# Attention: where the score maxima's matmuls ("leads") stand among the value matmuls

### What is the reference?

```python
xp = jnp.pad(x, ((0, 0), (p, p), (p, p), (0, 0)), mode='reflect')
q = _to_heads(_conv1x1(x, Wq, bq), N_HEADS)
k = _to_heads(_conv1x1(xp, Wk, bk), N_HEADS)
v = _to_heads(_conv1x1(xp, Wv, bv), N_HEADS)
energy = jnp.einsum('bhdq,bhdk->bhqk', q, k)
attn = jax.nn.softmax(energy, axis=-1)
out = jnp.einsum('bhdk,bhqk->bhdq', v, attn)
...
return gamma * out + x
```

### Which lines change?

In each group the leads are put at other places among the value pairs: one in front of the first pair, one behind it, one in front of the second, the rest behind it, instead of two in front of each pair. The number of matmuls, VectorE's order and all buffers stay as they are. In group 0 there is no value pair of the same step, and the order there stays the same.

```diff
@@ -755,9 +755,10 @@
                     js = lead_at[ahead][i] if ahead else range(0)
                     if i == 0 and n:
                         values(n - 1, KG, 0)
-                    leading(n + 2, js[:2])
+                    leading(n + 2, js[:1])
                     if i:
                         values(n, i - 1, 0)
+                    leading(n + 2, js[1:2])
                     if i == FOLD and n:
                         pe.wait_ge(hist_read, n + 1)
                         fold_heads(n - 1)
@@ -767,9 +768,10 @@
                         max_rows(n + 1)
                     if i == COUNT:
                         count_targets(n)
-                    leading(n + 2, js[2:])
+                    leading(n + 2, js[2:3])
                     if i:
                         values(n, i - 1, 1)
+                    leading(n + 2, js[3:])
                     if i + 1 < GROUPS:
                         scores(n, i + 1)
                     elif n + 1 < NIT:
```

### What did one profiled run look like?

The page is one execution under the profiler, slowest core; times in us unless marked ns, Lnnn a source line. Parts: engine busy times, 40 slices in busy tenths (PEclk is TensorE's granted clock), DMA queues, the critical chain, the costliest instruction groups (busy, mean ns, idle before and its releaser), DMA issues. The chain is left out here.

```text
span 5211.0 us, 65285 instructions
## 1 busy us (share of the span) xinstructions
PE 4489.2 (86%) x24854; PEld 1830.3 (35%) x24854; DVE 3351.5 (64%) x7417; ACT 1765.3 (34%) x2393; POOL 556.5 (11%) x572
## 2 busy tenths in 40 slices
PE   3546999999999999999999999999976655699999
PEld 1321222333322223333333333333323323466666
DVE  6886777666677666666666666666645551566664
ACT  2321333344433333443343444433431112233332
POOL 5330000000000000000000000000001002777200
PEclk7776999999999999999999999999987765899999
DMA  5323010210101101011011010110000001312000
GB/s 147 118 81 88 1 32 1 39 32 1 32 4 28 32 1 32 1 32 32 1 32 32 1 32 1 32 32 1 1 10 0 0 0 28 35 16 20 10 11 11
DMA packets 109325, 135.38 MB, mean 26 GB/s; under 512 B 49976, under 2 KB 93448, under 8 KB 106984
## 3 DMA queue, kind: packets, MB, share of 16 engines
q1 hardware_dynamic: 98248, 127.78, 9.7%
q0 software_dynamic: 10784, 3.63, 1.5%
HBM read 90.83 MB, written 40.53 MB: 25 GB/s over the span
## 5 line engine op out<-in xcount | busy, mean ns | idle before, releaser
L914 DVE TENSOR_REDUCE part<-ps_a 128x1 f32<-128x448 f32 x2800 | 1624.7, 619 | 1078.9 <-PE ps_a L674 1072.3
L635 ACT ACTIVATE prob<-ps_s 128x896 f32<-128x896 f32 x1344 | 1171.0, 915 | 1778.2 <-PE ps_s L718 1778.2
L743 PE MATMUL ps_o<-prob,vv 128*33 128x448 f32 (+1 forms) x5600 | 1409.4, 559 | 0.0
L674 PE MATMUL ps_a<-ka,qa 128*128 128x448 bf16 x2800 | 864.7, 367 | 192.4 <-DVE part L914 158.2
L715 PE MATMUL ps_s<-qf,kf 32*128 32x448 f32 (+1 forms) x5600 | 820.8, 599 | 1.9 <-ACT prob L635 1.9
L674 PEld LDWEIGHTS ps_a<-ka,qa 128*128 128x128 bf16 x2800 | 216.4, 99 | 1087.3 <-DVE part L914 645.1
L715 PEld LDWEIGHTS ps_s<-qf,kf 32*128 32x128 f32 (+1 forms) x5600 | 235.5, 185 | 528.1 <-issue 417.1
L1674 PE MATMUL ps_y<-we,hid 128*112 128x256 f32 x1792 | 395.6, 380 | 23.5 <-DVE xtok L1702 23.5
L1663 PE MATMUL ps_h<-xhT,we 128*128 128x448 f32 x896 | 348.2, 544 | 62.0 <-DMA bg<-in_ln_beta 54.4
L743 PEld LDWEIGHTS ps_o<-prob,vv 128*33 128x33 f32 (+1 forms) x5600 | 222.1, 109 | 460.5 <-issue 425.0
L1071 POOL MEMSET ident<- 128x128 f32 x1 | 0.2, 204 | 3468.9 <-POOLq L451 3468.9
(11 more groups left out here) (228 smaller groups left out, 3263.5 us busy)
## 6 DMA issues: line engine op xcount, KB each, us to landing
qf<-q_full SPq DMA_DIRECT2D x64, 392.0 KB, 10.3
qa<-q_parts SPq DMA_DIRECT2D x64, 196.0 KB, 3.8
ka<-k_parts SPq DMA_DIRECT2D x64, 196.0 KB, 5.6
raw<-in_edge SPq DMA_DIRECT2D x8, 1024.0 KB, 5.6
v_rows<-vrow SPq DMA_DIRECT2D x2, 3300.0 KB, 10.0
vv<-v_rows SPq DMA_DIRECT2D x16, 412.5 KB, 12.0
xtok<-in_x SPq DMA_DIRECT2D x2, 3136.0 KB, 22.3
q_full<-full SPq DMA_DIRECT2D x28, 224.0 KB, 2.3
```

The lines of the kernel that those rows point to most:

```text
L635: act.activation(prob[:, (n + i) % 2, at, :], ps_s[:, at, 0:CH], ACT.Exp).then_inc(prob_ok, 1)
L674: pe.matmul(ps_a[g % 2][0:w, 0:CH], qa[:, slot, q * P:q * P + w], ka[:, slot, kc * CH:(kc + 1) * CH], start=True, stop=True).then_inc(lead, 1)
L743: ins = pe.matmul(ps_o[o:o + VW, 0:CH], vv[0:r, slot, kt], prob[0:r, (n + i) % 2, g, :], start=(i == 0 and h == 0), stop=(i == KG) if half ...
L914: dve.tensor_reduce(part[0:w, m % 2, t, kc:kc + 1], ps_a[g % 2][0:w, 0:CH], AX.X, ALU.max)\
```

### What were the times without the change?

| what | value |
|---|---|
| median of three runs | 5218.48 us |
| profiled execution, time | 5212.77 us |
| profiled execution, span | 5211.0 us |
| PE busy | 4489.2 us, 86% of the span |
| PE weight loads (overlap PE) | 1830.3 us, 35% |
| DVE busy | 3351.5 us, 64% |
| ACT busy | 1765.3 us, 34% |
| leads, PE L674, 2800 | 864.7 us busy, 367 ns each, 192.4 us idle before them |
| maxima, DVE L914, 2800 | 1624.7 us busy, 619 ns each, 1078.9 us idle before them |
| values, PE L743 | 1409.4 us busy, no idle time before them |

### What was predicted before the run?

TensorE was taken to set the attention loop's time. Steps of four leads +7.6 us, groups of three +4.7 and steps with sorting and lists -8 made about +4 us: likeliest 5222 us, range 5195 to 5243.

### What happened to the run time?

Run time went up by 1.2%.

The changed kernel takes 5284.18 us (median of four runs, 5273.56 to 5287.42) against 5217.66 us before. The ratio is 1.0123 with a 95% interval of 1.0106 to 1.0141: slower by 66.5 us. The forecast was 5222 us, with a range up to 5243.

What follows compares the result with a forecast made beforehand.

Steps and rivals of the forecast that it cites:

- group 1 was counted as plain: Four plain groups in a step of four leads: 2 x 0.29 + 0.49 against 0.49 + 0.55, +0.04 us each.
- the long wait of 0.82 us: Group behind the one-hots, steps of four leads: the third lead's wait of 0.82 us stays.
- Steps of three leads: Some 47 steps, 2+1 visits becoming 1+2: they lose 0.10 us at the row maxima alone, +4.7 us in all.
- The price of an ordinary extra visit: Attention loop: an extra visit costs about 0.10 us, the removed wait gives 0.07 back; +0.04 us per plain group.
- The gain at the group behind the one-hots: Steps of four leads: the fourth lead goes behind a value pair of 0.88 us, so scores start 0.24 us earlier.
- The group with the row maxima: Steps of four leads: four single visits instead of two pairs that do not wait, +0.20 us.
- the steps with sorting and lists: There a late VectorE should hold up one lead instead of two in a row, estimated -8 us.
- The strongest case for the other side: Extra visits cost nothing and waits shrink: some 40 us faster, 5178 us; faster by over 0.2% was given 0.25.

### Why was the prediction wrong?

**The main cause.** The forecast was 5222 us, 4 us more than before; measured were 5284.18 us. A lead is a matmul whose result VectorE reduces to a score maximum. The fourth lead of group 1, now behind the second value pair, makes the work that stands behind it in VectorE's program, the one-hots, 0.6 us late. The third lead of the next group then waits 1.50 us instead of 0.82, and over the 4.2 us behind that wait TensorE's granted clock is 0.59 instead of 1.00. In the kernel before, moving that one lead and nothing else cost 82.6 us (5301.2 us against 5218.63). The change with group 1 left alone took 5164.91 us, 119 us less than the whole change (5284.18 us).

**What the clock cost and what the wait cost.** The whole change with the fold, eight small matmuls ahead of that wait, done twice over took 5222.25 us. That is 62 us less, although TensorE does more and the one-hots and the third lead come as late as in the changed kernel. With the wait partly filled, most steps keep the full clock. How the loss divides is seen in the last 60 steps that carry leads, in which VectorE neither sorts nor lists. They took 1840.7 us in the changed kernel, 1798.8 us with the repeated fold and 1756.9 us with group 1 in its old places. At full speed a step of four leads takes 31.03 us against 30.39 with group 1 in its old places, and a step of three 28.39 against 28.05; 34 x 0.64 + 26 x 0.34 = 31 us of the 84 are the later one-hots themselves, that is the longer wait and the extra visit. The other 53 us are the slower clock, of which the repeated fold gave 42 back, since 7 steps still fell. For the first 50 steps the loss is not divided.

**The step that failed: group 1 was counted as plain.** The sum gave each "plain" group of four leads 0.04 us for its extra visit, and took the long wait of 0.82 us as fixed. Both treat the place of a lead as a matter for TensorE alone, though the prediction itself put the waits down to VectorE's other work. VectorE's work too comes in the order of its program, and behind the four maxima of group 1 stand 3.6 us of one-hots (2.37 and 1.26 us). A lead that is issued one value pair later moves that whole block. The timeline before showed it: the one-hots began 0.17 us behind the scores, with only a short addition of 0.20 us between them and the fourth maximum. Steps of three leads suffer in the same way, though less: their second and third lead now come as a pair, and the wait grows from 0.54 to 0.96 us. They were to lose 0.10 us each and lost 0.25 (28.39 against 28.14).

**The clock was not in the sum at all.** The forecast held only durations at full speed. Behind the longer wait the value pair took 1.46 us instead of 0.88, a lead 0.48 instead of 0.29, the scores 1.98 instead of 1.15: 1.6 us more in one step. The lower of TensorE's two levels is 1.2 GHz and the upper 2.4; a mean of 0.59 is a stretch spent mostly at the lower. The Trainium skill, "TensorE: Matmul & The Clock Gate", section "What's actually happening", says that the clock is gated by how busy the array has been recently. The trace agrees, with 1.00 up to the end of the wait, 0.59 over the 4.2 us behind it and 1.00 again after that, and so does the filled wait, behind which 1.00 stays.

**What was right.** The price of an ordinary extra visit: with group 1 in its old places, a plain group took 3.99 us from lead to lead, before 3.94, +0.05 against the forecast +0.04. The gain at the group behind the one-hots: 5.77 us against 6.01 (from its first lead to the next group's), -0.24 as forecast. A visit costs 0.10 us beyond its matmuls (a single lead 0.29 us, a pair 0.49, so the second lead of a pair 0.20). The Trainium skill, "TensorEngine Tiling (Array Packing)", section "Key Properties", says that changing the tiling mode drains TensorE. The 0.10 us agree with that, though no run here took the drain by itself.

**What was mis-sized.** The group with the row maxima was to lose 0.20 us; it lost 0.02 (4.87 against 4.85 from lead to lead). And the steps with sorting and lists were to give 8 us: with group 1 in its old places, the first 15 steps alone gave 22.7 us (471.7 against 494.4). The kernel before had half-speed matmuls in 11 of these steps, this one in 3, and the time at the lower level fell from 48 to 17 us. Half of that difference, some 16 us, is an estimate of what the clock gave back; the rest is not taken apart. The strongest case for the other side, 5178 us by shorter waits, was thus nearer to what the change does outside group 1 (5164.91 us) than the forecast was, though not because a visit was free.

**What stays open.** The steps whose leads belong to a head's last chunk became 0.65 us shorter with group 1 in its old places (29.59 against 30.24), more than the other steps of four leads (30.39 against 30.48). The last leads of such a step are 64 wide instead of 128, and with group 1 in its old places a value pair's first matmul was seen to start 0.02 us behind such a lead, where it starts 0.29 us behind a full one; that this makes the difference is not shown. Nor does a run show why the clock falls in some steps and not in others with the same wait.

### What carries over to other kernels?

Before moving an instruction that another engine waits for, look at what stands behind that wait in the other engine's own program: a short operation may hold up a long block, and it is the block that comes back as a wait. A wait on a nearly full TensorE can cost twice, as here: once as idle time and again as slow matmuls behind it (31 and 53 us of the 84 in the last 60 steps). A reordering that loses as a whole may be good in all places but one; changing it place by place found 1.0% where the whole lost 1.2%.

### What did the runs show of the hardware that was not expected?

A single wait of 1.42 to 1.50 us in a step of some 30 us was followed by a lower clock. Behind the 1.50 us of the changed kernel the clock fell in all 34 of the last steps of four leads, behind the 1.42 us of the kernel with one lead moved in 28 of 34. In the stretches shown it was 0.59 over 4.2 us and 0.62 over 4.5 us. It is not the wait's length alone that decides. One earlier step of the changed kernel, with the same 1.50 us wait, kept full speed and took 31.03 us. In another, in which VectorE also works on the edges (`edge_work`), the wait was 2.38 us, and the granted clock was 1.00 around it:

```profile
706.80 0.36 PE L674 MATMUL ps_a<-ka,qa 128*128 128x448 bf16 x1 [2.38 <-DVE part L916]
```

```profile
699.50:712.50 13.00, 10.62 (x67) 3.56 (x70) 11.09 (x22) 3.96 (x5) 0.00 (x0) 1.00 1.01 221
```

The kernel before had half-speed matmuls in 7 of its last 60 steps with waits of 0.82 us and 0.17 us, and the kernel with the repeated fold in 7 of 60 with 0.71 us. Matmuls whose results change nothing, put into a wait, paid for themselves: 0.79 us more of them a step (1.67 against 0.88) and 62 us less in all.
